# GpSimd's mask additions: without the tiny addition ahead of each, and for all four pairs in two blocks of eight

**Profile.** How to read it: one execution, slowest core, us unless ns; L and a number is a source line. 1 busy time by engine, 2 the same in 40 slices (tenths; PEclk the granted TensorE clock), 3 DMA queues, 4 the chain that set the end, 5 groups by cost and what they waited for, 6 DMA issues and landing times.

```text
span 451.4 us, 9952 instructions
## 1 busy us (share of the span) xinstructions
PE 429.7 (95%) x3336; PEld 326.8 (72%) x3336; DVE 346.5 (77%) x961; ACT 353.7 (78%) x608; POOL 281.7 (62%) x233
## 2 busy tenths in 40 slices
PE   6895999999999999999999999999998899999996
PEld 6672667776777777777777767777775678878885
DVE  6996788888988978988888898889996483636352
ACT  5678978999987999988888998989998462718170
POOL 0695268999998479996868797679892601020000
PEclk9997999999999999999999999999999999999999
DMA  8995899999999499999969999999903001010101
GB/s 230 346 385 153 245 333 356 309 359 319 355 307 294 157 301 333 297 357 313 290 201 307 329 307 336 318 311 267 370 8 105 1 0 48 1 46 0 48 1 46
DMA packets 71334, 102.56 MB, mean 227 GB/s; under 512 B 4598, under 2 KB 37878, under 8 KB 71286
## 3 DMA queue, kind: packets, MB, share of 16 engines
q1 hardware_dynamic: 71282, 101.96, 71.6%
q10 hardware_dynamic: 4, 0.00, 0.0%
HBM read 87.26 MB, written 14.68 MB: 226 GB/s over the span
## 4 chain that ended last, share of the span: by engine, by line
PE 76%; DVE 10%; ACT 6%; issue 4%; DMA 2%; SPq 0%; ACTq 0%; DVEq 0%
PE bank_t L961 21%; PE bank_c L972 13%; PE bank_s L946 11%; PE bank_t L1067 6%; PE bank_m L877 4%; PE bank_s L951 3%; PE bank_m L1001 3%; PE bank_c L1083 3%; PE bank_m L1083 2%; PE bank_m L887 2%; PE bank_s L1067 2%; ACT scores L737 2%; DVE scores L1284 1%; PE bank_c L979 1%; PE bank_m L1085 1%
## 5 line engine op out<-in xcount | busy, mean ns | idle before, releaser
L1284 DVE CUSTOM_DVE_ANT_0 scores<-bank_s,ring 128x512 f32<-128x512 f32 x256 | 170.6, 684 | 36.9 <-PE bank_s L946 24.2
L547 POOL TENSOR_TENSOR ring<-ring,mask_add 128x1024 f32<-128x1024 f32 x90 | 193.4, 2149 | 0.0
L737 ACT ACTIVATE scores<-scores,row_low 128x512 f32<-128x512 f32 x256 | 178.0, 724 | 13.2 <-DVE row_low L1284 12.5
L961 PE MATMUL bank_t<-cst,scores 128*128 128x128 f32 x1024 | 154.4, 273 | 1.5 <-ACT scores L737 0.7
L961 PEld LDWEIGHTS bank_t<-cst,scores 128*128 128x128 f32 x1024 | 127.4, 141 | 34.5 <-issue 4.6
L946 PE MATMUL bank_s<-stack_k,stack_q 96*128 96x512 bf16 x256 | 99.2, 388 | 6.0 <-DMA stack_k<-term_rows 5.3
L746 ACT ACTIVATE probs<-bank_t 128x512 f32<-128x512 f32 x160 | 94.9, 593 | 7.0 <-PE bank_t L961 6.6
L1294 DVE COPY probs<-bank_t 128x512 f32<-128x512 f32 x96 | 65.9, 686 | 0.2 <-PE bank_t L961 0.2
L972 PE MATMUL bank_c<-probs,V 128*32 128x256 f32 x1024 | 61.9, 382 | 0.4 <-issue 0.4
L972 PEld LDWEIGHTS bank_c<-probs,V 128*32 128x32 f32 x1024 | 30.2, 109 | 22.1 <-issue 5.2
L816 ACT ACTIVATE g_now<-bank_t,b_col 128x512 f32<-128x512 f32 x24 | 16.5, 691 | 36.6 <-PE bank_t L1067 36.5
(11 more groups left out here) (153 smaller groups left out, 593.1 us busy)
## 6 DMA issues: line engine op xcount, KB each, us to landing
ring<-in_fside_Bx16xSxS SPq DMA_DIRECT2D x128, 512.0 KB, 8.1
stack_q<-term_rows SPq DMA_DIRECT2D x15, 384.0 KB, 5.9
stack_k<-term_rows SPq DMA_DIRECT2D x15, 384.0 KB, 8.6
term_rows<-parts SPq DMA_DIRECT2D x14, 384.0 KB, 5.1
term_rows<-parts SPq DMA_DIRECT2D x14, 256.0 KB, 4.9
term_rows<-parts SPq DMA_DIRECT2D x18, 128.0 KB, 5.0
probs<-in_x SPq DMA_DIRECT2D x4, 512.0 KB, 7.1
w_raw<-in_L_cond_W SPq DMA_DIRECT2D x2, 1024.0 KB, 6.9
```

What stands on the lines that cost most here:

```text
L547: pool.tensor_tensor(src, src, mask_add[:, bass.ds(b * NT + q, 2), :], ALU.add).then_inc(masked, 1)
L737: act.activation(scores[:, u % NSC, :], scores[:, u % NSC, :], ACT.Exp, scale=-1.0, bias=row_low[:, u % NSC:u % NSC + 1]).then_inc(exped, 1)
L961: mm = pe.transpose(t_bank(b, u)[:, P * k:P * k + P], scores[:, u % NSC, P * k:P * k + P], ident)
L1284: dve.tensor_tensor_reduce(out=scores[:, u % NSC, :], in0=s_bank(b, u)[:, :], in1=ring[:, slot_of(b, c), u % 4 // 2, u % 2, :], scale=-1.0 ...
```

**Starting point.**

| | before |
|---|---|
| median of 3 runs | 453.29 us (452.01 to 454.08) |
| the profiled execution | 453.15 us, its span 451.4 us |
| PE busy | 429.7 us (95%) |
| DVE busy | 346.5 us (77%) |
| ACT busy | 353.7 us (78%) |
| POOL busy | 281.7 us (62%) |
| POOL masks, line 547 | 90 of 2149 ns, 193.4 us |
| POOL tiny additions, line 544 | 90 of 198 ns, 17.9 us |
| PE mask matmuls, line 951 | 76 |
| busy from 80 to 120 us | PE 39.45, DVE 34.18, ACT 38.61, POOL 40.00 us |
| busy from 160 to 200 us | PE 39.80, DVE 35.27, ACT 39.22, POOL 37.30 us |

**Reference program.**

```python
x = rotate(x, theta, phi)
x = _ln(src) * (1.0 + scale) + shift
q, k, v = ...                                   # (4, 16, 512, 16) each
scores = einsum('bhqd,bhkd->bhqk', q / sqrt(16), k)
scores = scores + attention_bias                # (4, 16, 512, 512) float32, from HBM
scores = where(src_mask, -inf, scores)          # mask over (q, k), the same for all heads
ctx = softmax(scores) @ v
x = x + (ctx @ Wo + bo)
x = x + gelu2((_ln(x) * g2 + beta2) @ W1 + b1) @ W2 + b2
```

**Patch.** The tiny addition into `pool_spare` goes, and with it the tile. In blocks 5 and 6 of each batch j = 1 is no longer masked on TensorE but on GpSimd. `pool_masks`, the count of masks that VectorE waits for, is now a sum over the pairs so far.

```diff
-POOL_MASKS = 3 * HALVES
+POOL_ALONE = [5, 6]
...
-        pool_spare = sb("pool_spare", [P, 2 * RING])
...
         def on_pe(b, u):
             blk, j, q = unit(u)
-            return j == ON_PE or (b == 0 and blk < FIRST_ON_PE)
+            return j == ON_PE and blk not in POOL_ALONE or (b == 0 and blk < FIRST_ON_PE)
 
         def pool_masks(b, u):
 
-            blk, j, q = unit(u)
-            return b * POOL_MASKS + 3 * blk + j + 1 - (j > ON_PE) - 3 * FIRST_ON_PE
+            through = b * UNITS + u // 2 * 2
+            return sum(not on_pe(at // UNITS, at % UNITS) for at in range(0, through + 1, 2))
...
                 pool.wait_ge(bias_in[slot][h], arrivals(b, c))
 
-                pool.tensor_tensor(pool_spare[:, 2 * slot + h:2 * slot + h + 1], eps[:, :], eps[:, :], ALU.add)
                 q = 2 * (c // 2 % 2)
                 src = ring[:, slot, h, :, :]
                 pool.tensor_tensor(src, src, mask_add[:, bass.ds(b * NT + q, 2), :], ALU.add).then_inc(masked, 1)
```

**Effect.** New time over old: 1.0066, so slower.

| | before | after |
|---|---|---|
| median | 452.72 us (6 runs, 452.01 to 454.08) | 455.86 us (6 runs, 454.52 to 456.77) |
| ratio | | 1.0066, 95% interval 1.0044 to 1.0088 |
| the profiled execution | 453.15 us, span 451.4 us | 454.52 us, span 452.5 us |

The change made the kernel slower by 0.66%, 3.0 us (2.0 to 4.0 us). The profiled execution of after is the fastest of its six, so its trace shows only part of the loss, 1.1 us of span; a second trace of the same kernel, further down, shows 2.4 us.

The account below looks back on a forecast made before the run. It took TensorE as nearly always busy in attention, but GpSimd as the limit in batch 0. Batch 0 +2.8, batch 1 +0.5, batches 2 and 3 -1.5 us gave +1.8 us, about 455.1 us, range 452.8 to 457.2 us.

Parts of the forecast that it names:

- The sum: Whole kernel: 2.8 + 0.5 - 1.5 = +1.8 us, about 455.1 us, within 0.5% on the slow side, chance 0.50.
- The named path: Attention blocks: GpSimd at its limit in batch 0 (+2.8 us), some slack in batch 1 (+0.5), waits in batches 2 and 3 (-1.5).
- the way to a slower time: No slack in batch 1, ScalarE bounds swallow TensorE's gain in batches 2 and 3: +3.6 us, 456.9 us; slower: chance 0.40.
- A tiny addition costs 0.14 us: On GpSimd ahead of each mask: leaving out the tiny addition should save about 0.14 us per mask.
- Batch 0 loses 2.8 us: Batch 0, GpSimd without pause from 72.67 us: two more masks, 4.2 us, less ten tiny additions, 1.4 us, make +2.8 us.
- In batch 1 GpSimd is 1.3 us late, but TensorE's slack leaves 0.5 us: Batch 1: a wait hides one mask, the other makes the mask ending at 186.52 us 1.3 us late; put at +0.5 us.
- Batches 2 and 3 give back 1.5 us: Batches 2 and 3: GpSimd's waits take the extra masks; each gives back most of its 0.9 us, together 1.5 us.

**Why the prediction was right, and where its terms were off.**

**The main cause.** The kernel is 0.66% slower (1.0044 to 1.0088) because GpSimd can't fit two more masks of 2.1 us into its list before block 7 of batches 0 and 1, and VectorE, which needs the masks, waits. In the trace of the change six of VectorE's sums start 0.13 us behind the end of their mask. With only GpSimd's scale and shift of x, two additions of 2.4 us each, moved behind block 7 and all eight masks kept, none does, and the kernel took 0.9953 of the time before (0.9933 to 0.9972). The change itself, timed beside it on the same chip, took 1.0044, over 4 us more: that is what the wait for these masks costs. Between the traces of these two kernels 3.1 us are lost in batch 0 and 1.5 us in batch 1. About 0.84 us of such waiting was there before the change.

**The forecast of 455.1 us, inside 452.8 to 457.2 us, held** (455.86 us), and the way was right. The sum stood for 0.4%; the 0.66% measured is above it, and the second timing of the change, 0.44% (0.26 to 0.62%), is close to it. The named path was the right one: GpSimd at its limit in batch 0, partly in batch 1, free in batches 2 and 3. That the sum came so near is partly luck, for its terms were off against each other: by the traces they were +1.0 to +1.8, +1.0 and -0.65 us, where the sum had +2.8, +0.5 and -1.5. What the prediction named as the way to a slower time, no slack in batch 1 and stretches in batches 2 and 3 where ScalarE leaves TensorE's gain no room, is what came; only the smaller loss of batch 0 kept the time below the 456.9 us given for it. The terms:

- *A tiny addition costs 0.14 us.* Right: the pitch of masks, from start to start, fell from 2.24 to 2.11 us. With the tiny ones alone removed the kernel took 0.9991 of the time before (0.9979 to 1.0003), so removing them was harmless; with them kept and the masks moved it was 5.8 us slower and not 3.0.
- *Batch 0 loses 2.8 us.* Right in mechanism, too large: VectorE's sums fell back by 0.95 us over this batch in one trace of the change and by 1.78 us in another, and with the masks moved in batch 0 alone the kernel was 1.6 us slower (1.0 to 2.2). The step that failed is that GpSimd's last wait for a load was taken to end where it ended in the trace before, at 72.67 us. It ended at 70.61 and 71.73 us in the two traces after, 2.1 and 0.9 us earlier, and each of these microseconds is one lost less. From the end of that wait to the end of the mask for block 7, GpSimd's list did grow by 2.7 us, as the sum had it. The earlier end is within the ordinary spread of the loads: in the six traces without the tiny additions, whose lists are the same up to there, it lies anywhere from 70.08 to 72.97 us.
- *In batch 1 GpSimd is 1.3 us late, but TensorE's slack leaves 0.5 us.* The lateness was right, the slack was overrated: at the batch's start VectorE's sums were 0.67 us later than in the trace before, the first sum of block 7 came 1.2 us later still, 0.2 us of it came back, and the batch lost 1.0 us. In the trace before, that sum already stood 0.13 us behind its mask's end (186.53 and 186.66 us).
- *Batches 2 and 3 give back 1.5 us.* By ratio this was the worst-sized term: 0.46 and 0.19 us, together 0.65 us. In both, the four matmuls of 0.22 us were gone, but after a short way ScalarE was the limit, by its busy time in the windows below; no run eased ScalarE to show it by an experiment.

The last point is worth seeing, since in block 5 of batch 3 TensorE was busy all the time. Windows of the kernel before, block 5 of batch 3, then block 6 of batch 2 (length, busy us of PE, PEld, DVE, ACT, POOL, then granted clock, DMA share, GB/s):

```profile
316.60:324.50 7.90, 7.90 (x78) 5.87 (x77) 7.31 (x25) 7.72 (x15) 7.03 (x8) 1.00 1.05 389
...
256.00:264.30 8.30, 8.10 (x78) 5.68 (x77) 7.29 (x24) 8.22 (x16) 8.30 (x9) 1.00 0.96 308
```

And the same block of batch 3 with the masks moved and the scale and shift of x behind block 7:

```profile
313.90:321.70 7.80, 7.70 (x76) 5.51 (x75) 7.31 (x25) 7.72 (x15) 7.80 (x5) 1.00 1.05 388
```

ScalarE had 7.72 us to do in a block of 7.90 us. Taking 0.44 us from TensorE could bring at most the 0.1 to 0.2 us between the two, and brought 0.1 us; after it, ScalarE is busy 7.72 of 7.80 us and TensorE no longer all the time. In block 6 of batch 2 ScalarE was already busy 8.22 of 8.30 us, and there the gain is nought. Only block 5 of batches 0 to 2 gave the full 0.46 us: it carries projection matmuls for the next batch besides, and takes 10.70 us, of which before TensorE was busy 10.70 and ScalarE 9.66 to 10.18 us.

What stays open: the timed loss of the change is 3.0 us in one comparison and 2.0 us in the other, with intervals that overlap; the traces account for 1.1 and 2.4 us. Why the loads land earlier in one execution than in another isn't shown, nor whether leaving out the tiny additions has a part in it; the moved masks can't have, since they stand later in every list.

**What to carry to other kernels.**

An engine that is the least busy over the span can be the one that sets the end in a stretch: before giving it work, look for the stretch in which it never pauses, and compare the end of each of its results with the start of the consumer, since the list of waits may lay that wait to another engine. The same work is then free or costly depending on what stands ahead of it in the list: here moving two additions that nobody needed yet took over 4 us off the changed kernel, without taking work out. And what relief of the busiest engine can bring is bounded by the next one's busy time in that same block: 0.44 us less for TensorE (two matmuls of 0.22 us) was worth 0.46, 0.1 or 0 us.

**What the runs showed of the hardware.**

An addition of one column on GpSimd, recorded at 0.20 us, cost 0.14 us in the pitch of its neighbours, which it overlaps. A two-input addition of 1024 float32 columns took 2.15 us on average, with 98 of them (2152 ns) as with 90 (2149 ns). The Trainium skill, "GPSIMD Engine Reference", section "3.1 Elementwise — side-by-side cycle accounting", states 4497 ns for 2048 columns; half of it is an estimate of 2.25 us, and the trace's 2.15 us is 4% below it. VectorE's sums took 684 ns with 90 and with 98 masks, so the eight more did not slow them; no run has GpSimd idle beside them. The six times that a sum waited for a mask in the trace of the change, it started 0.12 to 0.14 us behind the mask's end.
